# A two-layer network on one core: another order of projections, experts' turns and decay parts in the B/C stage

### Which function is being tuned?

```python
h_BC = silu(conv(x @ in_proj_w[...].T))          # hidden, B and C; 8 groups of 128 states
A_c = A * softplus(dt + dt_bias)                 # chunks of 32 tokens
A_cum = cumsum(A_c)
Gm = einsum('bcihn,bcjhn->bcijh', C_c, B_c)      # per group
M = Gm * exp(segsum(A_c))
Yd = einsum('bcijh,bcjhp->bcihp', M, hid_c)
...                                              # carried state, D, gate, norm, out_proj
sc = h @ Wr.T ; g = softmax(sc) * top2 ; g /= g.sum()
hU = h @ U ; out = (g * hU) @ V ; out *= 0.9 + 0.2 * (g @ aw)
x = x + s * silu(out)
```

### Which lines change?

On TensorE the product of group 0 goes ahead of the first experts' up product, the totals come behind that, then all four projections of group 2, and only then the first turn. In groups 3 to 7 the second projection goes ahead of the turn and the third ahead of the up product. GpSimd makes both halves of the decay parts at the head of group 1. ScalarE makes the carried decay in group 1 instead of group 2, VectorE splits it at the end of group 1 and in group 2 instead of in group 3, the stacking DMA is issued ahead of the first weight loads of the hidden tiles, and the first burst with its exponentials stands in group 4 instead of 5.

```diff
-                    if s == 0 and isinstance(j, int) and j == 0:
-                        stack_parts()
...
+            stack_parts()
             first_half(0)
...
             for g in range(GROUPS):
                 w = g + 2
+                if g == 1:
+                    adt_parts(0)
+                    adt_parts(1)
                 for u in range(2):
                     add_far(g, u)
-                if g == 1:
-                    adt_parts(0)
...
                     add_far(g, u)
-                if g == 1:
-                    adt_parts(1)
...
-                    elif g < GROUPS and g != 5:
+                    elif g < GROUPS and (g, u) != (1, 2) and g != 4:
                         bc_silu_of(g, u - 2)
...
-                    if (g, u) == (2, 3):
+                    if (g, u) == (1, 2):
                         carried_decay()
-                    if (g, u) == (5, 2):
+                        bc_silu_of(1, 0)
+                    if (g, u) == (4, 2):
                         exps(0, 0, 4)
-                    if (g, u) == (5, 3):
+                    if (g, u) == (4, 3):
                         exps(0, 4, 8)
-                        bc_silu_of(5, 0)
-                        bc_silu_of(5, 1)
+                        bc_silu_of(4, 0)
+                        bc_silu_of(4, 1)
...
-                    if g == 3 and u in (1, 2):
-                        carried_parts(u - 1)
+                    if (g, u) in ((1, 3), (2, 0)):
+                        carried_parts(g - 1)
...
+            g_product(0)
             pe.wait_ge(early16, 2)
             expert_up(0)
-            g_product(0)
-            for g in range(2, GROUPS):
+            carried_totals()
+            for u in range(4):
+                bc_project(2, u)
+            expert_turn(0)
+            expert_up(1)
+            g_product(1)
+            for g in range(3, GROUPS):
                 bc_project(g, 0)
                 if g == 3:
                     expert_down(0)
+                bc_project(g, 1)
                 expert_turn(g - 2)
-                bc_project(g, 1)
-                expert_up(g - 1)
-                if g == 5:
+                if g == 4:
...
                     segment(0, 0)
...
                     segment(0, 1)
                 bc_project(g, 2)
-                if g == 5:
+                expert_up(g - 1)
+                if g == 4:
                     segment(0, 2)
                     segment(0, 3)
                 else:
                     g_product(g - 1)
                 bc_project(g, 3)
-                if g == 2:
-                    carried_totals()
-                if g == 5:
+                if g == 4:
                     for w in range(4, 8):
                         segment(0, w)
-                    g_product(4)
-                if g >= 3:
-                    expert_down(g - 2)
+                    g_product(3)
+                expert_down(g - 2)
```

More of the change, by code:

```diff
@@ L1435, in expert_down @@
                 pe.wait_ge(gff_ready if t >= 1 else log_step, t if t >= 1 else 1)
-                if t == 3:
+                if t == 2:
                     pe.wait_ge(exp_done, 8)
@@ L1453, in g_product @@
                     pe.wait_ge(g_ready, g)
-                if g == 4:
+                if g == 3:
                     pe.wait_ge(exp_done, 8)
@@ L1489, in _ @@
                     expert_down(0)
+                bc_project(g, 1)
                 expert_turn(g - 2)
-                bc_project(g, 1)
-                expert_up(g - 1)
-                if g == 5:
+                if g == 4:
                     pe.wait_ge(through_in, 16)
                     pe.wait_ge(stacked_in, 16 * 16)
-                    pe.wait_ge(gff_ready, 3)
+                    pe.wait_ge(gff_ready, 2)
                     segment(0, 0)
-                    pe.wait_ge(g_ready, 4)
+                    pe.wait_ge(g_ready, 3)
                     segment(0, 1)
                 bc_project(g, 2)
-                if g == 5:
+                expert_up(g - 1)
+                if g == 4:
                     segment(0, 2)
```

### Where does the old version spend its time?

The page is one execution under the profiler, slowest core; times in us unless marked ns, Lnnn a source line. Parts: engine busy times, 40 slices in busy tenths (PEclk is TensorE's granted clock), DMA queues, the critical chain, the costliest instruction groups (busy, mean ns, idle before and its releaser), DMA issues.

```text
span 758.9 us, 17551 instructions
## 1 busy us (share of the span) xinstructions
PE 665.9 (88%) x6816; PEld 426.8 (56%) x6817; DVE 533.2 (70%) x840; ACT 350.6 (46%) x601; POOL 366.2 (48%) x297
## 2 busy tenths in 40 slices
PE   2826879899999999999999999994758999999996
PEld 2313435556666566666666666663535666666654
DVE  5896765567778677865666666667674688697686
ACT  1735887564444644447444444444415243253331
POOL 4335665868877588754546665620003213123060
PEclk9887999999999999999999999996997999999998
DMA  7901010164455354413233323324000000000000
GB/s 207 351 24 29 14 44 17 30 153 110 127 125 126 77 125 113 120 43 66 62 81 71 77 64 84 70 43 166 1 1 1 2 1 1 15 2 15 1 2 28
DMA packets 112368, 51.00 MB, mean 67 GB/s; under 512 B 72976, under 2 KB 102448, under 8 KB 112304
## 3 DMA queue, kind: packets, MB, share of 16 engines
q1 hardware_dynamic: 112304, 50.09, 25.9%
HBM read 31.72 MB, written 9.44 MB: 54 GB/s over the span
## 4 chain that ended last, share of the span: by engine, by line
PE 71%; DVE 15%; ACT 7%; issue 3%; POOL 3%; DMA 1%; DVEq 0%; SPq 0%; POOLq 0%; ACTq 0%
PE bank L1386 34%; PE bank L1604 13%; PE bank L1583 5%; PE bank L1723 3%; PE bank L1556 3%; DVE area L1070 3%; PE bank L1704 3%; PE bank L1671 2%; PE bank L1687 2%; PE bank L1712 2%; DVE area L1268 2%; DVE area L1249 1%; PE bank L1374 1%; PE bank L1690 1%; POOL big L544 1%
## 5 line engine op out<-in xcount | busy, mean ns | idle before, releaser
L1070 DVE SCALAR_TENSOR_TENSOR area<-bank,conv_w_sb,area 128x510 f32<-128x510 f32 (+2 forms) x256 | 190.3, 745 | 44.6 <-ACT area L694 25.2
L528 POOL TENSOR_TENSOR ssq<-ssq,area 128x512 f32<-128x512 f32 x64 | 84.3, 1317 | 119.6 <-ACT area L793 119.3
L1604 PE MATMUL bank<-big,area 128*128 128x256 f32 (+1 forms) x512 | 121.5, 380 | 0.8 <-DVE area L1130 0.8
L1116 DVE COPY area<-bank 128x512 f32<-128x512 f32 x64 | 44.2, 691 | 91.0 <-PE bank L1556 91.0
L1604 PEld LDWEIGHTS bank<-big,area 128*128 128x128 f32 x512 | 92.4, 190 | 11.5 <-DVE area L1130 1.0
L1386 PE MATMUL bank<-xh,wt 128*128 128x512 f16 x256 | 88.8, 396 | 4.5 <-DVE area L1070 3.6
L1386 PE MATMUL bank<-xh,area 128*128 128x256 f16 (+1 forms) x384 | 90.2, 310 | 2.5 <-DVE area L1218 1.1
L721 ACT ACTIVATE area<-bank,conv_b_sb,conv_w_sb 128x512 f32<-128x512 f32 x64 | 49.7, 777 | 84.5 <-PE bank L1386 84.5
L726 ACT ACTIVATE area<-area 128x512 f32<-128x512 f32 x64 | 40.3, 630 | 104.1 <-DVE area L1070 104.1
L1386 PE MATMUL bank<-xh,wring 128*128 128x512 f16 x256 | 82.0, 380 | 0.1
L882 ACT ACTIVATE area<-bank 128x512 f32<-128x512 f32 x64 | 34.8, 597 | 73.5 <-PE bank L1690 73.5
(11 more groups left out here) (215 smaller groups left out, 1301.6 us busy)
## 6 DMA issues: line engine op xcount, KB each, us to landing
wring<-w_in_dram SPq DMA_DIRECT2D x80, 128.0 KB, 2.6
area<-area SPq DMA_DIRECT2D x128, 64.0 KB, 2.3
wring<-kept_dram SPq DMA_DIRECT2D x32, 256.0 KB, 2.7
big<-w_out_dram SPq DMA_DIRECT2D x1, 4096.0 KB, 17.1
kept_dram<-wt SPq DMA_DIRECT2D x16, 256.0 KB, 2.1
kept_dram<-area SPq DMA_DIRECT2D x16, 256.0 KB, 2.1
x_sb<-x_dram SPq DMA_DIRECT2D x2, 512.0 KB, 4.5
big<-w_gate_dram SPq DMA_DIRECT2D x1, 1024.0 KB, 5.0
```

Of the source, the lines that this page charges most:

```text
L528: pool.tensor_tensor(ssq[:, half, :], ssq[:, half, :], sq[s % 2], ALU.add).then_inc(ssq_done, 1)
L1070: ins = dve.scalar_tensor_tensor(d[:, :, k:SEQ], s[:, :, 0:SEQ - k], w(TAPS - 1 - k), d[:, :, k:SEQ], ALU.mult, ALU.add)
L1116: dve.tensor_copy(hT[s % 2], bank[2][:, :].rearrange("p (t c) -> p t c", t=HT)).then_inc(hT_ready, 1)
L1604: last = pe.matmul(bank[6 + t // 2][:, (t % 2) * EMB:(t % 2 + 1) * EMB], yg[s % 2][:, t * P:(t + 1) * P], w, start=False, stop=False, skip ...
```

### How long did it take before?

| what | value |
|---|---|
| time, median of 3 runs | 760.87 us (758.67 to 762.88) |
| profiled execution, own time | 760.93 us |
| its span in the trace | 758.9 us |
| mean granted clock of TensorE | 0.958 of full |
| TensorE busy | 665.9 us, 88% |
| VectorE busy | 533.2 us, 70% |
| ScalarE busy | 350.6 us, 46% |
| GpSimd busy | 366.2 us, 48% |

### Faster or slower?

Change in run time: -0.82%.

| what | before | after |
|---|---|---|
| median of 20 runs | 761.69 us (758.33 to 763.91) | 754.10 us (753.14 to 761.52) |
| profiled execution, own time | 760.93 us | 754.01 us |
| its span | 758.9 us | 752.0 us |
| TensorE, mean granted clock | 0.958 | 0.960 |

The ratio is 0.9918, with a 95% interval of 0.9898 to 0.9939: 6.2 us faster by the ratio, 4.6 to 7.8 us by its interval.

What follows compares the result with a forecast made beforehand. The B/C stage, where TensorE, VectorE and ScalarE release one another, was taken as the bound. About 7 of 10.76 us of waits kept, less slips, gave 6.5 us, the burst 0: 754.4 us, range 749.5 to 759.5.

Steps and rivals of the forecast that it cites:

- the B/C stage: Stage up to about 150 us where TensorE, VectorE and ScalarE release one another; ending it earlier starts the long loop earlier.
- four waits of VectorE, 10.76 us: VectorE's waits of 3.72 and 2.33 us in group 2, then 3.06 and 1.65 us; their total was the gain's ceiling.
- the projections held behind the first turn: Three of group 2's four projections on TensorE stand behind an 8.88 us wait, though weights and banks come free earlier.
- the decay at the end of group 2: ScalarE's carried decay there, with two table loads of 1.28 us and a third; VectorE waits another 3.06 and 1.65 us.
- ScalarE's decay costs little in group 1: Totals and decay fall where VectorE is busy with steps and routing and already has its taps; little cost.
- the early split: Decay parts moved from group 3 into groups 1 and 2 take back about 4 us there, ahead of the first weighting.
- sets the pace in group 3: Group 3 no longer pays the decay parts, but TensorE's own work, not VectorE, sets the pace by then.
- the burst costs the same one group earlier: The burst of segments with its 3.35 us wait comes one group earlier at the same cost: 0.
- the other side: Longer half clock on TensorE, group 1's last taps delayed, burst stalling longer: about 763 us; chance of slower 0.08.
- Keeping about 7 of the 10.76 us: Share of VectorE's four waits in the B/C stage kept as gain; less a little for slips, 6.5 us.

### Why was the prediction right?

The forecast was 754.4 us, 6.5 us faster; measured were 754.1 us against 761.7 us before, 6.2 us faster by the ratio. The main cause is that TensorE's projections, and with them the taps on ScalarE and VectorE, no longer stand behind waits that they do not need, and this took two moves. Before, three projections of group 2 stood behind an experts' turn that waited 8.88 us, and the next down product, with projections of group 3 behind it, waited 2.0 us for the decay that ScalarE made at the end of group 2, where it also held back its own taps. With both moves made and the burst left in group 5, the B/C stage took 99.4 us from VectorE's reciprocal to GpSimd's first masked block, against 106.3 us before: 6.9 us, the whole of what the span lost with the full change. With TensorE's order alone it took 102.6 us (3.7 us less), with the decay's move alone 102.5 us (3.8 us less), so each carries about half. These shares come from one profiled execution of each kernel; the medians (754.8 us with both, 755.1 and 755.8 us alone) have intervals that overlap and do not rank them.

Point by point:

- **That the gain lies in the B/C stage and passes whole to the end.** Right: 6.86 of 6.9 us lie there, and what follows took 615.7 us before and 615.6 us after.
- **That four waits of VectorE, 10.76 us, are the ceiling.** Right: these four are gone. From the reciprocal to the last tile of group 3 VectorE's idle time fell from 12.08 us, but only to 3.32 us, since 2.0 us of new waits came in (0.88 us for taps, 0.34 and 0.77 us for GpSimd's part of the weights), and its operations took 42.13 us instead of 40.40 us for the same work. So 7.03 us are gained there, and 6.86 us at the end of the stage.
- **That the projections held behind the first turn are one part of it and the decay at the end of group 2 another.** Right for the two moves as a whole: 3.7 and 3.8 us alone, 6.9 us together. Group 2's order alone brought only 1.2 us of the order's 3.7; there the first down product waited 4.7 us for the decay instead of 2.0 us, and VectorE still had 8.0 us of waits where it had 10.76, some of them in other places. The rest of the order's share came only with the projections put ahead in the later groups. Whether these are still needed once the decay is moved was not tried. The reading that the banks of the three held projections come free earlier was loose for the last of them: its bank came free with VectorE's last taps of group 1, which ended at 60.29 us before, 0.66 us ahead of the turn. The third and the fourth projection still ran 10.2 and 8.0 us earlier than before.
- **That ScalarE's decay costs little in group 1.** Right. ScalarE waits 8.67 us for the totals there, where it stood idle for 8.66 us before. Its taps for the last tile of group 1 end at 57.17 us and VectorE comes to them at 59.44 us, so VectorE does not starve: from the reciprocal to those taps it takes 22.46 us after and 21.89 us before. The 0.57 us between them are VectorE's own operations, slower beside GpSimd.
- **That the early split takes back about 4 us, which group 3 no longer pays.** Its size was right, 4.1 us of VectorE's time, of which the first 2.1 us stand ahead of the first weighting and the other 2.0 us behind it. Its net cost was not: with the split put back into group 3 (and the burst in group 5) the stage took 98.4 us against 99.4 us, so beside TensorE's new order the early place costs 1.0 us. Beside the old order it saved 0.8 us (102.5 us with it, 103.3 us without), because VectorE's waits took it in.
- **That TensorE's own work, and not VectorE, sets the pace in group 3.** Not so in the kernel after. From 59.44 to 82.43 us VectorE worked 20.61 of 22.99 us. TensorE's wait of 2.24 us there was for a SiLU on ScalarE, which waited 1.46 us for GpSimd's adding of the far tap, which waited 2.07 us for VectorE's taps. TensorE held the others back only behind that: after a further wait of 0.72 us for a gate it ran at 0.50 of full clock, the 1.2 GHz level, from 78 to 84 us, one down product took 3.75 us where others took 1.89 us, and VectorE then waited 2.73 us for its taps.
- **That the burst costs the same one group earlier.** Right: 99.46 us with it in group 4, 99.42 us in group 5. Its longest wait is 2.06 us in either place, instead of 3.35 us before, so the shorter wait came with TensorE's order (2.46 us with that alone, 3.35 us with the decay's move alone) and not with the place.
- **That the other side could win by a longer stretch of half clock and late taps in group 1.** It did not: one stretch at half clock fell into group 3, but the mean granted clock from 35 to 140 us was 0.88 before and 0.89 after, and the taps came in time.

Keeping about 7 of the 10.76 us was a judgement, and that it met the stage's 6.9 us was partly luck. The prediction took about 4 us off for the split. What the trace shows in its place, up to the last tile of group 3, is 2.0 us of new waits and 1.7 us of VectorE's operations running longer, while the split itself only moved from one group to another. Of the new waits 0.9 us go back to its early place: with the split back in group 3 they were 1.3 us instead of 2.2 us (both with the burst in group 5).

### What carries over to other kernels?

On an engine that works in program order, the work that feeds the other engines belongs ahead of a wait that it does not need, and after moving it the next wait on that engine has to be looked for: TensorE's order alone brought 3.7 us here, the decay's move alone 3.8 us, both 6.9 us, and group 2's order alone only 1.2 us, where the next wait grew from 2.0 to 4.7 us. Work that must be done early fits best where its engine stands idle and its consumers are busy with something else, as ScalarE's decay did. On VectorE the early split saved 0.8 us while VectorE still had waits to fill and cost 1.0 us once they were gone. To see where removed waits go, one compares idle and busy time of an engine between two points that enclose the same work: 8.8 us of idle time went here, and 1.7 us came back as slower operations. Where executions of a kernel spread by more than the effect, two marks inside the trace that every version has give a sharper measure than the whole time, as long as one says that each is a single execution.

### What did the runs show of the hardware?

VectorE and GpSimd slowed each other where the change put them side by side. The conversion of the experts' weights on VectorE took 1.23 us before and, with GpSimd's decay parts beside it, this after (VectorE's and GpSimd's timelines):

```profile
46.01 1.51 DVE L951 SCALAR_TENSOR_TENSOR area<-s,area 128x1024 f16<-128x1024 f32 x1
...
46.52 2.01 POOL L493 TENSOR_TENSOR area<-adt,area 128x512 f32<-128x512 f32 x1
```

GpSimd's subtraction took 1.21 us before, where it ran later in group 1. The conversion took 1.51 us in all five kernels of this document that have the parts there, and 1.23 us in the three that do not. The Trainium skill, page "SBUF — State Buffer", section "Who interferes with whom", says that a VectorE instruction with two SBUF inputs contends with a GpSimd instruction that reads SBUF. The trace agrees: both operations are of those kinds, and both were longer here, 1.51 against 1.23 us and 2.01 against 1.21 us.

The conversion of the projections' weights (line 945 before, 944 after) shows the same more strongly. In the B/C stage of all eight traces it took 0.67 to 0.69 us where GpSimd ran nothing beside it, and 1.51 to 1.74 us where a GpSimd operation had begun just before it. The one in group 3 before, and after with GpSimd's add:

```profile
88.76 0.67 DVE L945 SCALAR_TENSOR_TENSOR wt<-wring,wt 128x512 f16<-128x512 f32 x1
...
80.70 1.26 POOL L522 TENSOR_TENSOR area<-area 128x506 f32<-128x506 f32 x1
...
80.78 1.73 DVE L944 SCALAR_TENSOR_TENSOR wt<-wring,wt 128x512 f16<-128x512 f32 x1 [0.77 <-POOL wt L475]
```

This one operation is 1.06 of the 1.73 us by which VectorE's work grew up to the last tile of group 3. The larger operations of the split, 1.62 to 1.64 us, ran beside such an add in every trace, so what they take alone is not shown.

The granted clock of the second layer, which no kernel here changes, also differed between executions: the mean from 500 to 600 us of the span was 0.86 before and after, 0.90 with the burst in group 5, and 0.80 with the order or the decay alone. From the second mark to the end these executions took 615.7, 615.6, 614.4, 619.5 and 619.3 us. That is why the stage, and not the whole time, ranks the parts; what sets the clock there was not tried.
